# Attention program without a loop on TensorE, expert start moved into attention, second turn replaced by a product

## The chip, the cores and the metric

The kernel runs on one core of one Trainium2 chip. The core has five engines that run their own instruction streams and meet through semaphores: TensorE (PE: matmuls and transposes, into PSUM), VectorE (DVE), ScalarE (ACT), GpSimd (POOL) and SyncE (SP, which here only issues DMAs). The metric is device microseconds (us) of one execution; lower is better. A profiled execution gives a trace with every instruction's start and duration.

## The reference

Three layers, each added to what stood before. `x` and `y` are 128 pairs of 128 tokens.

```
h = _L0_tok_ref(x, y, ...)                       # soft Needleman-Wunsch, gradient with respect to theta
h = h + _L0_attn_ref(_layernorm(h), ...)         # relative-position attention, 8 heads, D = 128
h = h + _L0_ffn_ref(_layernorm(h), ...)
return h

def _L0_ffn_ref(x, ln_g, ln_b, attn_w, attn_b, ...):
    xf = x.reshape(b * s, d)
    normed = (xf - mu) / jnp.sqrt(var + 1e-05) * ln_g + ln_b
    x_attn = normed @ attn_w.T + attn_b + xf
    tok = x_attn.reshape(MICRO_BATCHES, e, t, d)     # rows go to the 8 experts by position
    h = gelu(einsum('meti,ehi->meth', tok, fc1_w) + fc1_b)
    y = einsum('meth,edh->metd', h, fc2_w) + fc2_b
    out = gelu(y.reshape(b * s, d) @ next_w.T + next_b)
    return out.reshape(b, s, d)
```

`x` of the feed-forward layer is already a layer norm, so its `normed` is a norm of a norm: the same centred row times a second factor per row, and then a gain and a bias per column.

## The kernel before, in words

Three stages follow each other, each a block of five programs (one per engine) with a barrier between blocks.

Stage 1 (lines 150 to 555) computes the alignment and stores it to `h_dram`.

Stage 2 (lines 556 to 1250) is attention: 16 rounds `g` of 8 items `b`. For an item, PE turns the softmax input (`turn_s`, L905), forms position and content scores of an item ahead (`scores`, L853), and multiplies with the values (`weighted`, L915). VectorE adds the scores (`add_scores`, L1163) and finds the maximum (L1167), GpSimd subtracts it (`centre`, L754), ScalarE takes the exponential (L1044) and copies position scores out (L1038). Between the items stand pieces of the next round's norm and projections (`turn_x`, L802; `queries`, `keys`, `values`) and of the last round's output (`turn_o`, `project`; the residual add on VectorE, L1181). The helper `rounds` writes rounds 0, 1 and 12 to 15 out and puts 2 to 11 in a loop of two rounds per pass, on every engine. Rows of a round are stored to `h2_dram`, one 512 KB tile per round.

Stage 3 (lines 1253 to 1600) has 16 steps `k`; step k takes expert k // 2 on one 1024-row tile (`s` = k % 2). Before the steps, PE folds `nextT` into all second weights (`fold`, L1425; result `WN`, copied by ScalarE in `keep`, L1494). For a step, VectorE computes mean and variance of the rows `Hn` (L1540, L1544), GpSimd two inverse roots (`pow`, L1384), VectorE the once-normalised rows `XF` (L1555) and the twice-normalised `NN` (L1562). PE turns both (`turn`, L1403), ScalarE copies them out as `XFT` and, with the gain and the bias, as `NT` (L1490). `project` (L1409) multiplies `NT` with `attnT`, VectorE adds `XFT` (`attended`, L1569) and so gives `XA`, the experts' input. In two halves of 512 columns PE then runs `hidden` (L1416) and `second` (L1433) with a gelu on ScalarE between and behind, and `turn_back` (L1442) before the last residual add (`final`, L1576). `turn(k + 1, 0)` stands at the end of a step's first half, `turn(k + 1, 1)` early in its second half, `project(k + 1)` at its end. On VectorE the norm of step k + 2 comes last in step k.

Order is given by the code alone: each engine runs its stream in order, and semaphores (`wait_ge`) hold it.

## Time and profile before

| | us |
|---|---|
| median of 3 runs | 1475.35 (1475.25 to 1476.81) |
| the profiled execution | 1476.14 |
| its span, first to last instruction | 1474.2 |
| stage 1, first instruction to last store's issue | 0 to 445.6 |
| stage 2, first instruction to last store's issue | 449.1 to 1135.8 |
| stage 3, from its first instruction | 1138.5 to 1474.2 |

Busy shares of the whole span are PE 77%, VectorE 73%, ScalarE 51%, GpSimd 32%, and hide three different stages. In the 40 slices of the profile's page the DMA engines are at 8 tenths and more through the middle of attention and at 3 in the expert stage, and GpSimd at 6 and at 1. PE is at 9 in nearly every slice of the expert stage and at 8 in attention. TensorE's granted clock is at full nearly everywhere from 500 us on.

A row of the timeline gives the start, the duration, the engine, the line, the operation, what is written and read, and in brackets how long the engine stood idle before and what ended it. A row of the chain of waits gives start, duration and what the end of the program waited for there. A row of the windows gives the stretch, its length, the busy us (and instructions) of PE, PE's weight loads, VectorE, ScalarE and GpSimd in it, the granted clock (1.00 is 2.4 GHz, 0.50 is 1.2 GHz), the DMA engines' share and GB/s. A row of the groups gives line, engine, operation, shapes and count, then busy us and mean ns of one, then the idle time before them.

### The profile page before, as it was taken

What the parts mean: (1) busy time and instruction counts of PE and PEld (TensorE: products, weight loads), DVE (VectorE), ACT (ScalarE), POOL (GpSimd) and SP (SyncE); (2) the same over time, 40 slices, a digit from 0 to 9 for tenths busy, and PEclk for the clock granted to TensorE, in tenths of its full rate; (3) what the DMA queues carried; (4) which work ended last, traced back from release to release, by engine and by line L of the source; (5) the groups of instructions that cost most, each with busy time, mean ns of one, the idle gap of its engine ahead of it and who ended that gap; (6) DMA issues with size and microseconds to landing.
All of it is one profiled execution on the core that took longest, in us unless ns stands there. A gap on an engine that the chain in (4) does not pass through costs nothing. (4 is left out here: it accounts for less than half of the span.)

```text
span 1474.2 us, 23574 instructions
## 1 busy us (share of the span) xinstructions
PE 1128.1 (77%) x7949; PEld 640.4 (43%) x7949; DVE 1071.9 (73%) x2678; ACT 758.6 (51%) x1122; POOL 469.6 (32%) x304
## 2 busy tenths in 40 slices
PE   5687888600002888888988889888896899999998
PEld 2333333200001455555555556555564544444443
DVE  4899999999994587778778877888764455554452
ACT  5433233300002677777777778777773444444443
POOL 0000000000002566666666676666643111111110
PEclk9999899955555799999999999999999899999999
DMA  4212111024423688888888988888884333333331
GB/s 118 61 58 93 79 58 58 0 86 171 171 114 99 190 242 258 245 244 247 245 238 255 263 251 245 244 255 258 233 241 157 134 115 114 114 113 101 99 109 49
DMA packets 211080, 236.78 MB, mean 161 GB/s; under 512 B 13005, under 2 KB 194765, under 8 KB 209485
## 3 DMA queue, kind: packets, MB, share of 16 engines
q1 hardware_dynamic: 211021, 236.02, 52.2%
q8 instruction: 33, 0.54, 0.2%
q14 instruction: 26, 0.21, 0.0%
HBM read 126.36 MB, written 105.43 MB: 157 GB/s over the span
## 5 line engine op out<-in xcount | busy, mean ns | idle before, releaser
L754 POOL TENSOR_TENSOR S<-S,mx 128x1024 f32<-128x1024 f32 x128 | 242.7, 1896 | 235.5 <-DVE mx L1167 235.5
L1163 DVE TENSOR_TENSOR S<-bank,BD 128x1024 f32<-128x1024 f32 x128 | 156.4, 1222 | 65.8 <-PE bank L853 62.5
L853 PE MATMUL bank<-KTm,QU 32*128 32x256 f32 x1024 | 183.1, 430 | 21.0 <-PE bank L853 20.7
L1038 ACT ACTIVATE FS<-bank 128x1024 f32<-128x1024 f32 x128 | 145.8, 1139 | 98.5 <-PE bank L853 97.0
L853 PE MATMUL bank<-Pm,QV 32*128 32x256 f32 x1024 | 185.2, 435 | 4.1 <-DVE S L1163 1.4
L1167 DVE TENSOR_REDUCE mx<-S 128x8 f32<-128x1024 f32 x128 | 156.2, 1220 | 4.4
L1044 ACT ACTIVATE PT<-bank 128x1024 f32<-128x1024 f32 x128 | 131.3, 1026 | 24.5 <-PE bank L905 21.0
L1520 ACT ACTIVATE HG<-bank,c 128x512 f32<-128x512 f32 x128 | 87.9, 686 | 105.8 <-PE bank L1416 102.5
L726 POOL MEMSET mhalf<- 128x8 f32 x1 | 0.1, 104 | 446.1 <-POOLq L186 446.1
L927 PE MATMUL bank<-ident 128*128 128x512 f32 x4 | 3.8, 1094 | 179.1 <-DVE powbase L1135 179.1
L905 PE MATMUL bank<-ident,S 128*128 128x128 f32 x1024 | 137.0, 277 | 3.1 <-POOL S L754 3.0
L1433 PE MATMUL bank<-HG,W2n 128*128 128x512 f32 x256 | 133.2, 612 | 0.0
L1384 POOL TENSOR_TENSOR rs<-pw,mhalf 128x8 f32<-128x8 f32 x32 | 53.0, 1658 | 249.9 <-DVE pw L1546 238.9
L905 PEld LDWEIGHTS bank<-ident,S 128*128 128x128 f32 x1024 | 114.8, 142 | 40.7 <-issue 40.7
L1416 PE MATMUL bank<-XA,W 128*128 128x512 f32 x256 | 125.7, 593 | 0.1
L853 PEld LDWEIGHTS bank<-KTm,QU 32*128 32x128 f32 x1024 | 79.0, 184 | 73.5 <-PE bank L853 73.0
L1569 DVE SCALAR_TENSOR_TENSOR XA<-bank,fcols,XFT 128x512 f32<-128x512 f32 x32 | 24.0, 751 | 104.2 <-PE bank L1409 102.4
L915 PE MATMUL bank<-PT,Vb 128*32 128x128 f32 x2048 | 82.5, 278 | 21.9 <-DVE On L1174 20.6
L853 PEld LDWEIGHTS bank<-Pm,QV 32*128 32x128 f32 x1024 | 79.9, 186 | 37.9 <-issue 26.0
L1148 DVE TENSOR_SCALAR Y<-Hx,mv,rs 128x128 f32<-128x128 f32 x128 | 48.8, 444 | 48.8 <-POOL rs L736 48.8
L1047 ACT ACT_TABLE_LOAD x1 | 1.3, 1283 | 153.4 <-PEq L186 153.4
L381 ACT ACTIVATE KK<-bank,neg2A 128x512 f32<-128x512 f32 x31 | 21.3, 688 | 114.3 <-PE bank L295 114.3
(191 smaller groups left out, 2347.2 us busy)
## 6 DMA issues: line engine op xcount, KB each, us to landing
f_dram<-FS SPq DMA_DIRECT2D x128, 516.0 KB, 4.5
BD<-f_dram SPq DMA_DIRECT2D x128, 512.0 KB, 5.3
kk_dram<-KK SPq DMA_DIRECT2D x6, 2056.0 KB, 6.3
KK<-kk_dram SPq DMA_DIRECT2D x6, 2056.0 KB, 9.2
h_dram<-late SPq DMA_DIRECT2D x16, 512.0 KB, 3.5
Hx<-h_dram SPq DMA_DIRECT2D x16, 512.0 KB, 6.1
Hr<-h_dram SPq DMA_DIRECT2D x16, 512.0 KB, 6.3
h_dram<-Hr SPq DMA_DIRECT2D x16, 512.0 KB, 6.9
```

The lines of the kernel that those rows point to most:

```text
L754: pool.tensor_tensor(S[b % 4][:, :, :], S[b % 4][:, :, :], mx[:, b % 4, :].unsqueeze(2).to_broadcast([128, HEADS, N]), ALU.subtract).then_ ...
L853: return pe.matmul(bank[:, 2 * r * N:2 * (r + 1) * N], left[rows, :], right[rows, :, :], start=True, stop=True)
L905: last = pe.transpose(psum[2][:, h * N:(h + 1) * N], S[b % 4][:, h, :], ident[:, :])
L915: last = pe.matmul(sums_bank[c * VW:(c + 1) * VW, j * N:(j + 1) * N], Vb[s][:, b, 4 * j + c, :], PT[b % 2][:, 4 * j + c, :], start=True, s ...
L1038: act.activation(FS[b % 4][:, :, 1:N + 1, :].rearrange("p a c z -> p a z c"), psum[0][:, :].rearrange("p (a z c) -> p a z c", a=HEADS // 2 ...
L1044: act.activation(PT[b % 2][:, :, :], psum[2][:, :].rearrange("p (h n) -> p h n", h=HEADS), ACT.Exp, scale=DK ** -0.5).then_inc(s_pe, 1)
L1163: v.tensor_tensor(S[b % 4][:, :, :].rearrange("p (a z) k -> p a z k", z=2), psum[1][:, :].rearrange("p (a z k) -> p a z k", a=HEADS // 2, ...
L1167: v.tensor_reduce(mx[:, b % 4, :], S[b % 4][:, :, :], AX.X, ALU.max).then_inc(s_m, 1)
L1384: pool.tensor_tensor(rs3[:, c, :], pw3[:, c, :], mhalf3[:, :], ALU.pow).then_inc(s_po3, 1)
L1416: pe.matmul(psum[3][:, (c % 2) * 512:(c % 2) * 512 + 512], W1[s][:, c * 128:(c + 1) * 128], XA[s][:, half * 512:(half + 1) * 512], start=T ...
L1433: last = pe.matmul(psum[2][:, 0:512], W2n[s][:, c, :], HG[half][:, c, :], start=(c == 0), stop=(c == FC - 1))
L1520: act.activation(HG[half][:, c, :], psum[3][:, (c % 2) * 512:(c % 2) * 512 + 512], ACT.Gelu, bias=c1[s][:, c:c + 1]).then_inc(s_gl, 1)
```

## The change

Attention, PE: all 16 rounds are written out instead of looped; the other engines keep their loop. The two matmuls that stood ahead of the first turn (L927) go. In their place stand the fold of all experts (now two experts per PSUM bank and copy), a product for `cn`, and a product of `attnT` with the norm's bias column. ScalarE copies the folds out and multiplies the gain into `attnT` once; so gain and bias leave the step. The fc2 weights are loaded at the start of attention, into the four score tiles `S_all`, which are not yet in use.

Attention, last rounds: the rows of steps 0 and 1 are loaded again, their statistics and factors are computed in rounds 14 and 15, `XF` of step 0 is formed in round 14 and turned in round 15, and the first scaled product stands before the last `divide`. SP ends without waiting for the landing of its last store. `H3` is the attention's `Hr`.

Expert steps: the second turn is gone. The second factor of each row (`rs3[:, 1, :]`) is stored to `c_dram` and read back with all 1024 factors in every partition (`cB`). VectorE forms `NT` as `XFT` times `cB` (`scaled`). Since the norm's second factor is then only a column factor of the turned rows, VectorE's order in a step becomes: `moments(k + 2)`, `final` of half 0, `scaled(k + 1)`, `first_norm(k + 2)`, `attended(k + 1)`, `final` of half 1. `project` writes another PSUM bank. `moments_again`, `second_norm` and `rows_once` are the pieces of that norm with their own counts, for steps 0 and 1; `expert` and `expert_folded` load the weights of those steps.

```diff
@@ attention, SP
                     sp.wait_ge(s_hx[0], 16)
+                    sp.dma_start(attnT[:, :], t["attnT"]).then_inc(s_c3, 16)
+                    for part in range(2):
+                        sp.dma_start(W2[:, 4 * part:4 * part + 4, :],
+                                     t["fc2"][4 * part:4 * part + 4, :, :].rearrange("e d h -> d e h")).then_inc(s_w2[part], 16)
                     load(Hx[1], GB, s_hx[1])
...
+                            if isinstance(g, int) and g == NG - 3:
+                                if b == 6:
+                                    rows_again(0)
+                            if isinstance(g, int) and g == NG - 1:
+                                if b == 1:
+                                    put_factors(0)
+                                if b == 2:
+                                    sp.wait_ge(s_nf, 1)
+                                    sp.dma_start(Hn[0][:, :, :].rearrange("p b d -> p (b d)"), h2_dram[1, :, :]).then_inc(s_hn[0], 16)
+                                if b == 3:
+                                    get_factors(0)
+                                if b == 7:
+                                    put_factors(1)
+                            if isinstance(g, int) and g == NG - 2:
+                                if b in (1, 2):
+                                    expert(b - 1)
+                                if b in (3, 4):
+                                    expert_folded(b - 3)
+                                if b == 6:
+                                    rows_again(1)
...
                     sp.wait_ge(s_h2, NG * 2)
+                    sp.wait_ge(s_h2o, (NG - 1) * 16)
                     sp.dma_start(h2_dram[NG - 1, :, :], ...).then_inc(s_h2o, 16)
-                    sp.wait_ge(s_h2o, NG * 16)
@@ attention, GpSimd
+                            if isinstance(g, int) and g == NG - 2 and b in (3, 5):
+                                powers_again((b - 3) // 2)
+                            if isinstance(g, int) and g == NG - 1 and b in (4, 6):
+                                powers_again(2 + (b - 4) // 2)
@@ attention, PE
-                    pe.wait_ge(s_powin, 2)
-                    for _ in range(2):
-                        pe.matmul(psum[2][:, 0:512], ident[:, :], view(ident[:, :], 0, [[0, 4], [1, 128]]), start=True, stop=True)
+                    def fold(e):
+                        if e % 4 == 0:
+                            pe.wait_ge(s_w2[e // 4], 16)
+                        if e >= 4 and e % 2 == 0:
+                            pe.wait_ge(s_wn, e // 2 - 1)
...
+                    def turn_rows():
+                        pe.wait_ge(s_fs, NG * GB)
+                        pe.wait_ge(s_nf, 1)
+                        for b in range(GB):
+                            last = pe.transpose(psum[0][:, b * N:(b + 1) * N], XF[:, b, :], ident[:, :])
+                        last.then_inc(s_tp, 1)
...
+                    for e in range(EXPERTS):
+                        fold(e)
                     turn_x(0, 0)
...
+                            if g == NG - 1 and b == 5:
+                                turn_rows()
...
-                    rounds(pe, round_)
+                    for g in range(NG):
+                        round_(g, g % 2)
@@ attention, ScalarE
+                    act.activation(attnT[:, :], attnT[:, :], ACT.Copy, scale=fcols[:, 0:1]).then_inc(s_ab, 1)
+                    for pair in range(EXPERTS // 2):
+                        keep(pair)
                     apply_x(0, 0)
@@ attention, VectorE (moments_again, second_norm, rows_once: the norm of steps 0 and 1)
+                            if isinstance(g, int) and g == NG - 2:
+                                if b == 1:
+                                    moments_again(0)
+                                if b == 4:
+                                    second_norm(0)
+                                if b == 5:
+                                    rows_once()
+                            if isinstance(g, int) and g == NG - 1:
+                                if b == 2:
+                                    moments_again(1)
+                                if b == 5:
+                                    second_norm(1)
                     rounds(v, round_)
+                    scaled_once()
                     divide(NG - 1, GB - 1)
@@ experts, SP
+                    def put_factors(k):
+                        sp.wait_ge(s_po3, 2 * k + 2)
+                        sp.dma_start(c_dram[k % 2, :, :], rs3[:, 1, :]).then_inc(s_cp, 16)
+                    def get_factors(k):
+                        sp.wait_ge(s_cp, 16 * k + 16)
+                        sp.wait_ge(s_nt, k)
+                        sp.dma_start(cB[:, :], c_dram[k % 2, :, :].rearrange("i b -> (i b)").partition_broadcast(128)).then_inc(s_cb, 16)
...
+                        if k + 2 < NG:
+                            put_factors(k + 2)
+                            get_factors(k + 2)
@@ experts, PE
-                            if half:
-                                turn_back(k, s, 0)
-                                if more:
-                                    turn(k + 1, 1)
+                            if half:
+                                turn_back(k, s, 0)
...
-                                project(k + 1) if half else turn(k + 1, 0)
+                                project(k + 1) if half else turn(k + 1)
@@ experts, ScalarE
-                                if half and more and c == 2:
-                                    copy_nn(k + 1)
@@ experts, VectorE
+                    def scaled(k):
+                        v.wait_ge(s_cb, k * 16 + 16)
+                        v.wait_ge(s_ft, k + 1)
+                        v.tensor_tensor(NT[:, :].rearrange("d (b i) -> d b i", b=GB), XFT[:, :].rearrange("d (b i) -> d b i", b=GB),
+                                        cB[:, :].rearrange("d (i b) -> d b i", b=GB), ALU.mult).then_inc(s_nt, 1)
+                    def first_norm(k, s):
+                        v.wait_ge(s_tp, k)
+                        for b in range(GB):
+                            last = v.tensor_scalar(XF[:, b, :], Hn[s][:, b, :], mv3[:, b, 0:1], rs3[:, 0, b:b + 1], ALU.subtract, ALU.mult)
+                        last.then_inc(s_nf, 1)
...
-                        if more:
-                            norm_again(k + 1, 1 - s)
+                        if not last_two:
+                            moments(k + 2, s, e + 1)
                         final(k, s, e, 0)
+                        if more:
+                            scaled(k + 1)
+                        if not last_two:
+                            first_norm(k + 2, s)
                         if more:
                             attended(k + 1, 1 - s)
                         final(k, s, e, 1)
-                        if not (isinstance(e, int) and e == EXPERTS - 1):
-                            norm(k + 2, s, e + 1)
```

The order of instructions shows it at three places. First PE in the second half of an expert step, before (`GT` is turned by `turn_back`, `NN` by `turn`):

```order
L1416 MATMUL bank<-XA,W 128x512 [waits s_gl,s_xa]
L1416 MATMUL bank<-XA,W 128x512 [waits s_gl]
L1442 MATMUL bank<-ident,GT 128x128 [waits s_gt]
L1442 MATMUL bank<-ident,GT 128x128 x3
L1403 MATMUL bank<-ident,NN 128x128 [waits s_nf]
L1403 MATMUL bank<-ident,NN 128x128 x7
L1433 MATMUL bank<-HG,W2n 128x512 [waits s_gt,s_gl]
```

and after:

```order
L1571 MATMUL bank<-XA,W 128x512 [waits s_gl,s_xa]
L1571 MATMUL bank<-XA,W 128x512 [waits s_gl]
L1587 MATMUL bank<-ident,GT 128x128 [waits s_gt]
L1587 MATMUL bank<-ident,GT 128x128 x3
L1578 MATMUL bank<-HG,W2n 128x512 [waits s_gt,s_gl]
```

The eight transposes of `NN`, with their wait for VectorE, no longer stand between `turn_back` and the second products.

Second VectorE in the expert steps, before, from the last residual add of a step (its output is `H`) on:

```order
L1576 TENSOR_TENSOR H<-bank,H 128x512 [waits s_h30,s_nx]
L1540 BN_STATS st<-Hn 128x6 [waits s_hn0]
L1540 BN_STATS st<-Hn 128x6 x7
L1542 MEMSET idle 128x1 [waits s_v3]
L1544 BN_AGGR mv<-st 128x2 x8
L1546 TENSOR_SCALAR pw<-mv 128x8 [waits s_v3]
L1549 TENSOR_TENSOR rr<-mv,rs 128x8 [waits s_po3]
L1550 TENSOR_TENSOR rr<-rr,rs 128x8 [waits s_v3]
L1551 TENSOR_SCALAR pw<-rr 128x8 [waits s_v3]
L1555 TENSOR_SCALAR XF<-Hn,mv,rs 128x128 [waits s_tp]
L1555 TENSOR_SCALAR XF<-Hn,mv,rs 128x128 x7
L1560 TENSOR_TENSOR rr<-rs 128x8 [waits s_po3]
```

and after, from the same add (`H3` is `Hr` now):

```order
L1688 TENSOR_TENSOR Hr<-bank,Hr 128x512 [waits s_h30,s_nx]
L1652 BN_STATS st<-Hn 128x6 [waits s_hn1]
L1652 BN_STATS st<-Hn 128x6 x7
L1654 MEMSET idle 128x1 [waits s_v3]
L1656 BN_AGGR mv<-st 128x2 x8
L1658 TENSOR_SCALAR pw<-mv 128x8 [waits s_v3]
L1661 TENSOR_TENSOR rr<-mv,rs 128x8 [waits s_po3]
L1662 TENSOR_TENSOR rr<-rr,rs 128x8 [waits s_v3]
L1663 TENSOR_SCALAR pw<-rr 128x8 [waits s_v3]
L1688 TENSOR_TENSOR Hr<-bank,Hr 128x512 [waits s_h31,s_nx]
L1674 TENSOR_TENSOR NT<-XFT,cB 128x1024 [waits s_ft,s_cb]
L1668 TENSOR_SCALAR XF<-Hn,mv,rs 128x128 [waits s_tp]
```

Before, the statistics and both factors are followed at once by `XF`; after, `XF` of that step comes behind the next residual add and the product `NT<-XFT,cB` of the step between.

Third PE at the start of attention, before:

```order
L927 MATMUL bank<-ident 128x512 [waits s_powin,s_c2]
L927 MATMUL bank<-ident 128x512
L802 MATMUL bank<-ident,Xn 128x128 [waits s_xn]
L802 MATMUL bank<-ident,Xn 128x128 x3
L807 MATMUL bank<-XT,wqkvT 128x512 [waits s_xt]
```

and after:

```order
L1065 MATMUL bank<-c,nextT 128x8 [waits s_c2]
L1067 MATMUL bank<-fcols,attnT 128x1 [waits s_c3]
L1052 MATMUL bank<-nextT,S_all 128x128 [waits s_w20]
L1052 MATMUL bank<-nextT,S_all 128x128 x15
L1052 MATMUL bank<-nextT,S_all 128x128 [waits s_wn,s_w21]
L1052 MATMUL bank<-nextT,S_all 128x128 x7
L1052 MATMUL bank<-nextT,S_all 128x128 [waits s_wn]
L1052 MATMUL bank<-nextT,S_all 128x128 x7
L922 MATMUL bank<-ident,Xn 128x128 [waits s_xn]
L922 MATMUL bank<-ident,Xn 128x128 x3
L927 MATMUL bank<-XT,wqkvT 128x512 [waits s_xt]
```

The 32 fold matmuls and their waits for weights and copies stand ahead of the first turn of `Xn`, where the two matmuls with `ident` stood.

## Rows read from the trace of the kernel before

**Rows 1.** Windows: a looped round, an unrolled one, round 14, round 15.

```profile
579.23:619.48 40.25, 36.12 (x394) 23.55 (x394) 32.34 (x80) 30.89 (x46) 25.88 (x16) 1.00 0.85 250
981.50:1021.40 39.90, 35.79 (x394) 23.59 (x393) 32.23 (x80) 30.82 (x46) 25.89 (x16) 1.00 0.87 252
1061.30:1099.60 38.30, 35.62 (x393) 23.33 (x392) 24.16 (x35) 30.61 (x47) 17.49 (x9) 1.00 0.84 244
1099.60:1135.40 35.80, 28.17 (x318) 19.55 (x318) 22.22 (x35) 15.88 (x22) 15.60 (x8) 1.00 0.56 166
```

**Rows 2.** Chain of waits at the expert stage's entry: start us, us, what.

```profile
1141.32 6.39 DMA W<-fc_in
1147.75 5.70 PE bank L1425 x32
...
1154.33 3.72 PE bank L1425 x32
...
1160.21 1.98 PE bank L1409 x4
...
1162.28 1.96 PE bank L1416 x4
```

**Rows 3.** Timeline of PE, one expert step.

```profile
1198.70 1.88 PE L1409 MATMUL bank<-NT,attnT 128*128 128x512 f32 x4
...
1206.27 2.07 PE L1433 MATMUL bank<-HG,W2n 128*128 128x512 f32 x4
1208.83 1.09 PE L1403 MATMUL bank<-ident,XF 128*128 128x128 f32 x8 [0.49 <-DVE XF L1555]
...
1216.22 2.07 PE L1433 MATMUL bank<-HG,W2n 128*128 128x512 f32 x4
1218.13 1.88 PE L1409 MATMUL bank<-NT,attnT 128*128 128x512 f32 x4
```

**Rows 4.** Chain of waits through the norm of an expert step.

```profile
1182.47 1.55 DVE st L1540 x8
...
1184.99 1.65 POOL rs L1384
...
1187.24 2.06 DVE XF L1555 x8
...
1190.49 1.72 PE bank L1416 x4
...
1192.65 0.87 PE bank L1403 x8
```

**Rows 5.** Timeline at the border of attention and expert stage.

```profile
1135.44 0.35 SPq L721 DMA_DIRECT2D h_dram<-Hr  x1
1138.48 0.82 SPq L1329 DMA_DIRECT2D Hn<-h_dram  x2
```

**Rows 6.** Timeline at the start of attention.

```profile
467.28 1.65 ACT L1002 ACTIVATE Xn<-Y,nb,rs 128x128 f32<-128x128 f32 x4 [16.91 <-POOL nb L742]
...
468.98 0.66 PE L802 MATMUL bank<-ident,Xn 128*128 128x128 f32 x4
```

**Rows 7.** Windows at the start of attention.

```profile
468.00:476.00 8.00, 5.33 (x22) 2.21 (x21) 2.49 (x16) 6.40 (x14) 0.00 (x0) 0.93 0.22 67
476.00:499.50 23.50, 21.21 (x79) 10.52 (x78) 11.87 (x37) 10.93 (x14) 10.56 (x9) 0.50 0.57 170
```

**Rows 8.** DMA issues of the whole run: count, KB each, median us to landing.

```profile
Hn<-h_dram SPq DMA_DIRECT2D x16, 512.0 KB, 4.4
...
g<-ln_g_in SPq DMA_DIRECT2D x1, 64.0 KB, 3.1
```

**Rows 9.** Prices: one row of the timeline, two of groups by line.

```profile
442.36 1.22 DVE L544 TENSOR_TENSOR late<-big_b,Tb 128x1024 f32<-128x1024 f32 x1
...
L1044 ACT ACTIVATE PT<-bank 128x1024 f32<-128x1024 f32 x128 | 131.3, 1026 | 24.5 <-PE bank L905 21.0
...
L1148 DVE TENSOR_SCALAR Y<-Hx,mv,rs 128x128 f32<-128x128 f32 x80 | 29.9, 435 | 32.5 <-POOL rs L736 32.5
```

339 lines of the change are left out of this document (181 added, 158 removed).

## The prediction

> **What bounds the kernel now.** I read the windows by round first. In the middle of the attention stage a looped round lasts 40.25 us and an unrolled one 39.90; TensorE (PE) is busy 36.1 and 35.8 us of them, VectorE 32, ScalarE 31, GpSimd 26 [rows 1], so PE's own stream sets the round. The same view shows the last two rounds emptier: round 14 (38.3 us) has 24 us of VectorE work instead of 32, since there is no later round to normalise, and in round 15 PE is busy only 28 of 35.8 us, a chain through all engines.
>
> Then the chain of waits across the entry of the expert stage. Reading its rows down, nothing runs beside the chain that could end first: the fc2 weights land 6.39 us after issue, the fold of all experts takes 5.70 + 3.72 us of PE, and the first product with attnT starts at 1160.21, the first `hidden` at 1162.28 [rows 2]. The attention stage had issued its last store at 1135.44, and the new stage's first instruction came at 1138.48 [rows 5]. So 27 us pass between two busy stages.
>
> Last, one expert step on PE's timeline. Two bursts of the second product look alike, but from the one at 1206.27 the next burst starts 2.56 us later and from the one at 1216.22 it starts 1.91 us later [rows 3]. The difference, 0.65 us, is the wait for XF, which the first of them names. The chain shows where it comes from: statistics, pow on GpSimd and XF run one behind the other from 1182.47 to 1189.3 while PE gets through its half step [rows 4]. Nearly all else in the step touches; from one `project` to the next, 1198.70 to 1218.13, it is 19.43 us [rows 3].
>
> **The change part by part.**
>
> *Expert step.* The eight transposes of NN go: 0.87 us, the row at 1192.65 [rows 4]. The XF wait goes as well (0.65), because `first_norm` for step k+2 now stands in step k, behind `turn(k+1)`, so XF is ready half a step early. What comes instead is on VectorE: one 128x1024 product of two SBUF tiles, 1.22 us by the nearest row [rows 9], in place of eight tensor_scalars. What is late next? Count from the end of XF's turn, about 1209.8: two `hidden` take 1.72 [rows 4], `turn_back` follows, its residual add ends near 3.3, the product near 4.6, XF near 6.8; PE reaches `project` at 1218.13 now [rows 3], 8.4 later, and without NN at 7.5. That is 2.9 us of slack for the product; if its strided reading doubled it to 2.4 us it would still hold. ScalarE loses its copy of NN and is off the path. So the step is 19.43 - 0.87 - 0.65 = 17.91 us, and 15 of the 16 steps have it: 15 x 1.52 = **-22.8 us**. Bounds: -13 if the XF wait merely moves to the product (0.87 alone), -26 if another 0.2 us of wait for the gelus goes too.
>
> The factors travel through DRAM: 4 KB out, then 512 KB spread over the partitions, into one buffer. The get for step k+2 waits for the product of k+1, and behind it on SP's queue stand the next rows and weights. It is issued near 13 us of one step and needed near 13 us of the next. A plain 512 KB load lands in 4.4 us, and 64 KB made of one vector spread over 128 partitions in 3.1 [rows 8]; I take 5 us, hidden by 17.9 us of PE work. Cost zero.
>
> *Entry of the expert stage.* Fold, first statistics, first XF, its turn and the first scaled product all move into attention, and SP no longer waits at the end for the landing of the last store. The stage then begins with `project(0)`. Its start lies between 1135.8 (issue over) and 1138.5 (as now) [rows 5]; I take 1136.5. From project to `hidden` is 2.07 us as before [rows 2], so 1138.6 instead of 1162.28: **-23.7 us** (bounds -21.7 to -24.4). The H3 rows land some 6 us in and are wanted 10 us in.
>
> *Rounds 14 and 15.* These receive the moved work. Statistics to pow input 2.5 us, the pow 1.65, XF 2.1 [rows 4], the latter three per norm. Round 14 then has about 29.5 us of VectorE, still below the 32.2 of an ordinary round, which takes 39.9: between 0 and +1.6, I take +1. Round 15 runs as a chain, so 2.5 us of statistics and 0.6 of second norm stand nearly in full in it, PE's eight turns and ScalarE's copy hide, the product hides in the wait for the last sums: +3, bounds 0 and +6. Together **+4**.
>
> The Trainium skill, "SBUF — State Buffer", section "Who interferes with whom", says that a VectorE instruction with two SBUF inputs and a GpSimd one that reads SBUF block each other for the whole instruction. That speaks against placing such work beside the centring on GpSimd. Rows agree for the neighbour case: Y's tensor_scalars take 435 ns on average in the loop [rows 9], against some 260 for XF where GpSimd rests (2.06 us for eight) [rows 4]. By it `rows_once` would cost 1.4 us more in round 14; the +1.6 bound covers that.
>
> *Attention's loop.* Ten looped rounds become unrolled on PE only. A wholly unrolled round is 0.35 us shorter [rows 1]. As PE is the bound, I give PE all of it: 10 x 0.35 = **-3.5 us**; if it belonged to the engines still looped, 0.
>
> *Start of attention.* Here the fold stands in front of `turn_x(0, 0)` on PE, and its four copies in front of `apply_x` on ScalarE. Now Xn starts at 467.28 and takes 1.65 us, its turn at 468.98 [rows 6]. The fc2 load is issued near 454, when the first rows are in; with the 6.4 us of today's landing its first half is there near 460. Fold 5.7 + 3.7 us [rows 2] ends near 469.4, the last copy (128x1024 from PSUM, 1.03 [rows 9]) near 470.5, Xn near 472: **+3**. Bounds: +1 if the weights land two us sooner; +7 if all 64 matmuls run as slowly as the first ones. The clock is the unknown. The granted clock was 0.93 in 468 to 476, after PE's warm-up, then 0.50 (the 1.2 GHz level) to 499.5, although PE was busy 21.2 of 23.5 us [rows 7]. If the fold keeps it at 2.4 GHz, up to half of 21.2 us, less what other engines hold, say 8 us, comes back; if it falls sooner, the 5.3 busy us of 468 to 476 double.
>
> "TensorE: Matmul & The Clock Gate" of the Trainium skill, section "Why this matters for your kernels", advises to warm up with matmuls and to leave no idle gap between bursts. The fold does the first, and the wait for copies and Xn behind it breaks the second. No row shows this kernel with both; by the gap alone the start would be +8 instead of +3.
>
> *Sum:* -22.8 - 23.7 + 4 - 3.5 + 3 = -43.0 us. The profiled execution took 1476.14 us (span 1474.2 and 1.94 around it), so 1433.1 there; the median of the runs is 0.8 below that execution: **1432 us**.
>
> **The rivals.**
>
> - *Clock kept at the start.* PE's eight busy us of fold speak for it, the idle stretch behind them and the half clock of a 90% busy PE [rows 7] against. 1432 - 8 = 1424.
> - *The tail or the start swallows more*: round 15 at +6, the fold at +8, no gain from the loop: 1432 + 3 + 5 + 3.5 = 1443. For it: round 15 is a chain, statistics, two pows, a turn and a product are put in it; against: each engine has gaps there.
> - *The wait only moves.* The scaled product comes late for `project`, since on VectorE it stands behind statistics, pow and the residual add: 15 x 0.65 = 10 us lost, 1442. Against it the 2.9 us of slack.
> - *The broadcast becomes the step* (the other side). One buffer makes a loop: product, issue, landing, product. With 1.2 + 0.5 us around it, a landing of L gives a step of L + 1.7 once L is over 16.2 us. The change as a whole breaks even when the steps eat the other terms: 17.91 + 43.0/15 = 20.8 us, so L = 19 us for 512 KB, and beyond it the kernel is slower: L = 20 gives 1432 + 15 x 3.8 = 1489. For it: weights and rows queue behind that get; against it the 3.1 and 4.4 us landings [rows 8].
> - *The change doesn't do what it says:* if the first project still waits for its scaled rows at the stage's start, the -23.7 shrinks. The product is issued ahead of the last `divide` where VectorE idles, so at most some 3 us: 1435, inside the forecast.
>
> **How the numbers follow.** Forecast 0.62 (own range 1426 to 1439); clock kept 0.12; tail or start 0.12; the wait moved 0.10; broadcast 0.04, of which 0.03 above the old time. To hold 8 in 10 the range takes in part of the lower and of both upper cases: 1421 to 1446. A change of under 0.2% (3 us) can't be told from none here. Every case but the broadcast stays 30 us below the old time: faster 0.96, same 0.01, slower 0.03.
>
> **What would show it.** In the changed profile: steps of 17.9 us between `project` bursts and no wait named XF; the product's start well before `project`, with its own wait short; first `hidden` within 3 us of the stage's start; rounds 2 to 11 at 39.9 us; round 14 under 39.9 and round 15 some 3 us longer; the first turn_x near 472, and a clock of 0.50 behind it. The forecast is wrong if the product waits for cB, if the steps stay above 18.5 us, or if the clock of the first 30 us of attention differs.

## The result, and the profile after

The changed kernel takes 1438.22 us (median of 4 runs, 1436.58 to 1439.64) against 1476.01 before (4 runs, 1475.25 to 1476.81): a ratio of 0.9744, 95% interval 0.9727 to 0.976. The prediction was 1432 us with a range of 1421 to 1446. In the profiled executions the span fell from 1474.2 to 1437.1 us. Cut at the same events in both traces (first and last `divide` of a round, first `project`), the 37.1 us lie here:

| stretch | before | after | difference | predicted |
|---|---|---|---|---|
| stage 1, to the first instruction of attention | 449.08 | 447.20 | -1.9 | 0 |
| from there to the first `divide` | 55.71 | 58.32 | +2.6 | +3 |
| rounds 0 to 13 | 561.55 | 561.69 | +0.1 | -3.5 |
| round 14 | 38.44 | 39.30 | +0.9 | +1 |
| round 15, to its last `divide` | 25.56 | 31.59 | +6.0 | +3 |
| last `divide` to first `project` | 29.87 | 6.13 | -23.7 | -23.7 |
| first `project` to the end | 313.99 | 292.87 | -21.1 | -22.8 |

Stage 1 runs the same code in both kernels; over all profiled executions of this study the first instruction behind it came between 447.2 and 450.7 us, so its -1.9 is scatter. The prediction counts the entry to the first `hidden`, the row here to the first `project`; from `project` to `hidden` it expects 2.07 us before and after.

Windows of the changed kernel: a round that only TensorE (PE) has unrolled, one that all engines have, round 14, round 15.

```profile
706.70:746.91 40.21, 35.87 (x392) 23.52 (x392) 32.20 (x80) 30.80 (x47) 25.89 (x17) 1.00 0.86 250
979.50:1019.39 39.89, 35.78 (x396) 23.60 (x396) 32.22 (x81) 30.79 (x46) 25.89 (x17) 1.00 0.86 252
1067.21:1106.51 39.30, 36.31 (x400) 23.53 (x404) 30.12 (x65) 29.25 (x43) 20.73 (x11) 1.00 0.93 279
1106.51:1138.10 31.59, 23.73 (x248) 17.29 (x245) 23.22 (x49) 12.73 (x18) 16.89 (x9) 0.89 0.60 183
```

The first row still has the 40.2 us of a looped round in [rows 1]: PE's loop was not what cost 0.35 us. The last row has 23.2 us of VectorE and a clock of 0.89. Round 15 between the same events in the kernel before, then in two kernels below that run the changed kernel's attention code for this round (e7, e2):

```profile
1104.78:1130.34 25.56, 20.51 (x244) 14.11 (x241) 16.04 (x26) 12.08 (x18) 13.71 (x7) 1.00 0.59 179
...
1109.12:1138.96 29.84, 22.41 (x248) 15.97 (x245) 23.05 (x49) 12.75 (x18) 16.91 (x9) 0.94 0.61 192
...
1105.59:1138.56 32.97, 25.31 (x248) 17.99 (x245) 22.88 (x48) 12.74 (x18) 16.91 (x9) 0.84 0.59 177
```

VectorE does 7.2 us more in the changed round, and the round is 6.0 us longer. Two things make it so. One is VectorE's new work, part of it in 8-column instructions beside GpSimd's large ones, on the timeline of the changed kernel:

```profile
1112.15 2.36 POOL L868 TENSOR_TENSOR Hr<-Hr,bout 128x1024 f32<-128x1024 f32 x1
1112.92 1.62 DVE L1361 TENSOR_SCALAR pw<-mv 128x8 f32<-128x8 f32 x1
...
1126.56 1.90 POOL L863 TENSOR_TENSOR S_all<-S_all,mx 128x1024 f32<-128x1024 f32 x1 [3.24 <-DVE mx L1329]
1126.84 1.64 DVE L1365 TENSOR_TENSOR rr<-mv,rs 128x8 f32<-128x8 f32 x1
1128.51 0.17 DVE L1366 TENSOR_TENSOR rr<-rr,rs 128x8 f32<-128x8 f32 x1
```

An 8-column instruction takes 0.17 us; the two that begin inside a GpSimd instruction end when it ends (1114.54 against 1114.51, 1128.48 against 1128.46). In e4 and e7, where GpSimd's instruction begins earlier in the round, the first of them lasts 1.38 and 1.25 us, again to within 0.03 us of GpSimd's end. `rows_once` in round 14 is stretched too: 3.25 us instead of the 2.06 of [rows 4].

The Trainium skill, "SBUF — State Buffer", section "Who interferes with whom", has the rule that fits: VectorE and GpSimd share one pair of ports, and where both need them the second to ask waits for the whole instruction of the first. These rows agree, with 1.45 us more on VectorE per collision.

The other is TensorE's clock, which was at the 1.2 GHz level from 1118.3 to 1121.8 and from 1132.0 to 1135.4 us. PE's turn of the softmax input near the end of the round, in the changed kernel and then in the kernel before:

```profile
1133.42 1.94 PE L1025 MATMUL bank<-ident,S_all 128*128 128x128 f32 x8 [0.52 <-POOL S_all L863]
...
1126.54 1.06 PE L905 MATMUL bank<-ident,S 128*128 128x128 f32 x8 [0.45 <-POOL S L754]
```

Cut at the `divide` of each item, the changed round falls 2.2 us behind over the statistics, 1.3 over the first slow stretch, 1.3 over the norm and 1.2 over the second. In the slow stretches PE's own bursts are 1.4 and 1.0 us longer, so my estimate is 3.5 us for VectorE's work, collisions included, and some 2.3 for the clock. e7 agrees: with one slow stretch instead of two its round 15 is 1.8 us shorter (0.4 of it by the shorter collision), and e2, with 10.2 us at the low level, is 1.4 longer.

The chain of waits at the entry of the expert stage, which answers to [rows 2]:

```profile
1143.94 0.28 issue
1144.23 3.75 PE bank L1564 x4
1147.98 2.32 PE bank L1571 x4
```

Load and fold are gone from the entry: PE (L1564 is `project`, L1571 `hidden`) stands behind nothing but its own issue. The last store was issued at 1143.20 and PE began at 1144.23, 0.7 us after that issue was over (0.34 us long), where before the new stage came 2.7 us after it [rows 5]. But the first `project` takes 3.75 us instead of 1.98. The windows there:

```profile
1142.00:1144.00 2.00, 0.37 (x4) 0.18 (x2) 0.69 (x1) 0.46 (x1) 0.00 (x0) 0.56 0.00 0
1144.00:1146.00 2.00, 1.77 (x2) 0.84 (x3) 0.00 (x0) 0.00 (x0) 0.00 (x0) 0.50 1.00 346
...
1150.00:1152.00 2.00, 2.00 (x5) 0.87 (x5) 2.00 (x11) 0.92 (x2) 0.00 (x0) 1.00 0.21 61
```

The granted clock had fallen to the 1.2 GHz level at the thin end of attention and was back at 1150, so the first step took 19.86 us, the second 17.81.

One step on PE's timeline, which answers to [rows 3]:

```profile
1181.90 1.88 PE L1564 MATMUL bank<-NT,attnT 128*128 128x512 f32 x4
...
1189.48 2.07 PE L1578 MATMUL bank<-HG,W2n 128*128 128x512 f32 x4
1191.38 1.04 PE L1556 MATMUL bank<-ident,XF 128*128 128x128 f32 x8
...
1197.85 2.07 PE L1578 MATMUL bank<-HG,W2n 128*128 128x512 f32 x4
1199.75 1.02 PE L1564 MATMUL bank<-NT,attnT 128*128 128x512 f32 x2
```

From `project` to `project` it is 17.85 us (the last row, a `project` too, is cut short by the end of the view); the turn now starts 1.90 us after the burst, as `project` does, and no wait for XF stands in brackets. VectorE beside it:

```profile
1177.38 2.01 DVE L1674 TENSOR_TENSOR NT<-XFT,cB 128x1024 f32<-128x1024 f32 x1
1179.30 2.14 DVE L1668 TENSOR_SCALAR XF<-Hn,mv,rs 128x128 f32<-128x128 f32 x8
1182.96 1.61 DVE L1681 SCALAR_TENSOR_TENSOR XA<-bank,abias,XFT 128x512 f32<-128x512 f32 x2 [1.53 <-PE bank L1564]
```

The product takes 2.01 us, not 1.22, and still ends 2.5 us before `project`.

At the start of attention, timeline and windows in place of [rows 6, 7]:

```profile
468.37 1.64 ACT L1147 ACTIVATE Xn<-Y,nb,rs 128x128 f32<-128x128 f32 x4
470.06 1.12 PE L922 MATMUL bank<-ident,Xn 128*128 128x128 f32 x4 [2.65 <-ACT Xn L1147]
```

```profile
468.00:476.00 8.00, 4.20 (x9) 1.90 (x9) 0.47 (x2) 6.13 (x15) 0.00 (x0) 0.61 0.14 42
476.00:499.50 23.50, 20.35 (x86) 9.09 (x87) 11.53 (x49) 12.10 (x15) 8.62 (x6) 0.62 0.49 146
```

Counted from the stage's start the turn is 22.86 us in, against 19.90 before: the 3 us of the sum. The clock falls sooner (0.61 for 0.93) and is back sooner (0.62 for 0.50). The advice against idle gaps in the Trainium skill, "TensorE: Matmul & The Clock Gate", section "Why this matters for your kernels", fits the sooner fall, behind a gap of 2.65 us; the +8 us that I had set beside it did not come.

### The profile page after: what moved, and what is told of

Its sections match the earlier page's. It is cut to its first block and busy times, and to the rows that moved or that the text cites. A ratio compares the mean times of both kernels' runs of the same rounds, so it can differ in the third digit from the quotient of the medians.

```text
span 1437.1 us, 22913 instructions
## 1 busy us (share of the span) xinstructions
PE 1110.3 (77%) x7819; PEld 629.9 (44%) x7819; DVE 1069.9 (74%) x2550; ACT 738.9 (51%) x1104; POOL 468.8 (33%) x303
## 5 line engine op out<-in xcount | busy, mean ns | idle before, releaser
L863 POOL TENSOR_TENSOR S_all<-S_all,mx 128x1024 f32<-128x1024 f32 x128 | 242.7, 1896 | 235.3 <-DVE mx L1329 235.3
L1325 DVE TENSOR_TENSOR S_all<-bank,BD 128x1024 f32<-128x1024 f32 x128 | 156.3, 1221 | 58.0 <-PE bank L973 54.4
L973 PE MATMUL bank<-KTm,QU 32*128 32x256 f32 x1024 | 181.6, 427 | 22.8 <-PE bank L973 20.8
L1329 DVE TENSOR_REDUCE mx<-S_all 128x8 f32<-128x1024 f32 x128 | 156.2, 1220 | 4.4
L1189 ACT ACTIVATE PT<-bank 128x1024 f32<-128x1024 f32 x128 | 131.0, 1024 | 27.0 <-PE bank L1025 23.4
L1025 PE MATMUL bank<-ident,S_all 128*128 128x128 f32 x1024 | 138.0, 278 | 4.7 <-POOL S_all L863 4.6
L1025 PEld LDWEIGHTS bank<-ident,S_all 128*128 128x128 f32 x1024 | 115.3, 142 | 42.4 <-issue 41.7
L1571 PE MATMUL bank<-XA,W 128*128 128x512 f32 x256 | 126.2, 595 | 0.0
L1542 POOL TENSOR_TENSOR rs<-pw,mhalf 128x8 f32<-128x8 f32 x28 | 45.8, 1636 | 207.4 <-DVE pw L1658 196.8
L1035 PE MATMUL bank<-PT,Vb 128*32 128x128 f32 x2048 | 82.8, 279 | 24.2 <-DVE On L1336 23.7
L1688 DVE TENSOR_TENSOR Hr<-bank,Hr 128x512 f32<-128x512 f32 x32 | 22.0, 686 | 89.2 <-PE bank L1587 89.2
```

The lines of the kernel that those rows point to most:

```text
L863: pool.tensor_tensor(S[b % 4][:, :, :], S[b % 4][:, :, :], mx[:, b % 4, :].unsqueeze(2).to_broadcast([128, HEADS, N]), ALU.subtract).then_ ...
L973: return pe.matmul(bank[:, 2 * r * N:2 * (r + 1) * N], left[rows, :], right[rows, :, :], start=True, stop=True)
L1025: last = pe.transpose(psum[2][:, h * N:(h + 1) * N], S[b % 4][:, h, :], ident[:, :])
L1035: last = pe.matmul(sums_bank[c * VW:(c + 1) * VW, j * N:(j + 1) * N], Vb[s][:, b, 4 * j + c, :], PT[b % 2][:, 4 * j + c, :], start=True, s ...
L1189: act.activation(PT[b % 2][:, :, :], psum[2][:, :].rearrange("p (h n) -> p h n", h=HEADS), ACT.Exp, scale=DK ** -0.5).then_inc(s_pe, 1)
L1325: v.tensor_tensor(S[b % 4][:, :, :].rearrange("p (a z) k -> p a z k", z=2), psum[1][:, :].rearrange("p (a z k) -> p a z k", a=HEADS // 2, ...
```

## The experiments

The kernels ran in three groups (e1 to e4, e5 to e8, e9 to e11), each on one chip with runs of the kernel before. Times of the kernels made from the changed one scatter by some 4 us up or down between runs; what is smaller is read from stretches of the trace.

**PE's loop put back.**

```diff
-                    for g in range(NG):
-                        round_(g, g % 2)
+                    rounds(pe, round_)
```

> The changed kernel with rounds 2 to 11 of attention looped again on TensorE, as they were before the change. My prediction gave the unrolling 3.5 us (0.35 in each of ten rounds). The trace of the changed kernel has these rounds at 40.21 to 40.29 us all the same, so the theory now: the 0.35 us belongs to the engines that are still looped, and this kernel takes the time of the changed one, within 2 us, rounds 2 to 11 at 40.2. Rival (the prediction): TensorE's loop did cost something that another thing in the changed kernel eats: then these rounds rise to 40.55 and the time by 3.5 us.

Measured: 1485.93 us (6 runs, 1481.84 to 1488.54), ratio to before 1.0063 (1.005 to 1.0076). Both expectations missed by far: with the loop, the change as a whole would have been 0.6% slower than the kernel before. Rounds 3, 5, 7 and 9, each with a jump back of the two-round loop at its end, take 50.3 to 51.8 us, rounds 2, 4, 6 and 8 40.2. PE's timeline at the first turn, and the instruction queue of the whole run (packets, MB):

```profile
664.20 0.47 PE L1025 MATMUL bank<-ident,S_all 128*128 128x128 f32 x1 [3.65 <-issue]
669.16 1.75 PE L1025 MATMUL bank<-ident,S_all 128*128 128x128 f32 x7 [4.49 <-issue]
```

```profile
q8 instruction: 69, 1.13, 0.3%
```

PE waits for nothing but its own issue, twice: 8.1 us, and the clock is low behind it (0.47 us for one turn). The queue of the kernel before shows 33 packets and 0.54 MB. 36 packets more are 9 for each of four turns: code is fetched anew. From 650 to 980 us, which holds the four turns, the kernel before moves no packet of this queue, this one 33. Fetching alone is not the price: the changed kernel, whose rounds are written out, moves 26 packets in that stretch (58 in the run), and between 500 and 1000 us PE has no wait over 1.5 us in it, against two at each of the four turns here.

**All engines unrolled.**

```diff
 def rounds(eng, body):
-                body(0, 0)
-                body(1, 1)
-                with eng.Fori(1, NG // 2 - 2) as it:
-                    ...
-                for g in range(NG - 4, NG):
+                for g in range(NG):
                     body(g, g % 2)
```

> The changed kernel with the ten looped rounds of attention written out on all five engines instead of on TensorE alone. Theory: rounds 2 to 11 fall from 40.25 to the 39.85 us of rounds 1, 12 and 13, ten times 0.4: 3.5 to 4 us less in all. Rival: rounds 2 to 11 differ from 1, 12 and 13 by something else than looping (their place in the stage): then nothing moves, within 1 us.

Rounds 2 to 11 take 39.89 to 39.92 us, and rounds 0 to 13 together 558.30 against 561.69: the 3.4 us are there, and they belong to the loops of the other four engines. Which of them was not tried. The median, 1439.24 (1432.95 to 1441.91; ratio 0.9749, 0.9731 to 0.9767), does not show them within its scatter; in the profiled execution round 15 alone, at a clock of 0.84, took 1.4 us of them back.

**The second group's norm in round 14.** `moments_again(1)`, `second_norm(1)` and their powers move to round 14; `mv3`, `pw3` and `rs3` get a second copy.

```diff
                             if isinstance(g, int) and g == NG - 2:
                                 ...
+                                if b == 2:
+                                    moments_again(1)
                                 ...
+                                if b == 6:
+                                    second_norm(1)
-                            if isinstance(g, int) and g == NG - 1:
-                                if b == 2:
-                                    moments_again(1)
-                                if b == 5:
-                                    second_norm(1)
```

> The changed kernel with the statistics, powers and second norm of the second row group moved from round 15 to round 14 (three small tiles doubled for it); the factor transfers, the turn of XF and its copy stay in round 15. Theory: the VectorE work in round 15's chain (3.9 us from 1110.58 to 1114.46, of which 1.5 us is one stretched 8-column instruction, and 2.1 us from 1126.84 to 1128.9, again 1.5 stretched) and the pow between two centres on GpSimd made round 15 6.8 us longer; without them it falls from 35.7 to 30.5 (28.8 before the change), round 14 stays under 39.9, and the kernel gains 4 to 5 us. Rival: the extra transfers on SyncE's queue and TensorE at 1.2 GHz made it longer: then round 15 stays above 34 us and the gain is under 2 us.

Windows of its rounds 14 and 15:

```profile
1070.03:1110.45 40.42, 35.83 (x396) 23.24 (x396) 35.56 (x85) 29.00 (x43) 23.84 (x13) 1.00 0.90 262
1110.45:1136.75 26.30, 21.36 (x252) 15.01 (x249) 17.92 (x27) 12.98 (x19) 13.72 (x7) 1.00 0.68 207
```

Round 15 falls by 5.3 us to 26.30, 0.7 above before, with the factor transfers, the turn and the copy still in it; round 14 takes 1.1 of it. So the norm's share on VectorE and its powers brought the price into the round, and the transfers that stayed did not. The clock went with it: it is at full here, as in all four profiles without this norm in round 15 (the kernel before, e3, e6, e9), and at 1.2 GHz for 3.4 to 13.7 us of the round in all nine with it. So e3 doesn't tell the norm's own time from the clock's. The two stretched instructions come again in round 14, where the round hides most of them. Round 14 ends above 39.9, against the expectation. The median (1439.48, 1435.39 to 1443.4; 0.9761, 0.9747 to 0.9775) does not show the gain.

**Dummy products at the end of attention.**

```diff
                     project(NG - 1, 0)
+                    keep_warm(3)
                     turn_o(NG - 1, 1)
+                    keep_warm(3)
                     project(NG - 1, 1)
+                    keep_warm(6)
```

> The changed kernel with twelve dummy 128x128 products of the identity on TensorE in the waits of the last four bursts of attention (3 + 3 + 6). Theory: the first project and the first expert step run partly at the 1.2 GHz level (granted clock 0.50 in 1144 to 1148, 0.73 in 1148 to 1150, 1.00 after) since TensorE had been thinly busy in the 6 us before; with the dummies the clock is up at the first project or soon after, its two products take half of their 3.75 us, the first step falls from 19.86 to 18 to 18.5, and the kernel gains 1.5 to 3.5 us. Rival: the clock rises as late as before, or the dummies stand in the chain: 0, or 1 to 2 us slower.

The first step takes 17.78 us and the first `project` 1.96, as hoped, but the time is 1439.97 (0.9758, 0.9746 to 0.9771). The dummies cannot be given the credit: the profiles of seven kernels without these dummies (e3, e5, e7 to e11) have the first step at full clock as well, three (the changed kernel, e1, e2) at half. What decides it stays open.

**The loop's place.** The kernel of e1, and the kernel before, each with waits that are already met put ahead of attention on PE; two of them go into one instruction, so 127 and 129 instructions.

```diff
+                    for _ in range(254):
+                        pe.wait_ge(s_c3, 16)
                     for e in range(EXPERTS):
                         fold(e)
```

```diff
+                    for _ in range(258):
+                        pe.wait_ge(s_c2, 16 * NC2)
                     pe.wait_ge(s_powin, 2)
```

> The kernel of e1 (TensorE's rounds 2 to 11 looped again) with 127 more instructions that only wait for a semaphore already reached, on TensorE ahead of the fold, where it waits for weights anyway. The whole computation is the same. Theory from e1's trace: its four turns of the loop cost 10 to 11 us each, and the instruction queue moved 36 packets more than in the kernel before (69 against 33), 9 per turn: the loop's code is fetched again at each turn because it lies on one 256-instruction block more than before. Counted in the compiled code, TensorE's loop has 1672 instructions and starts at 2899 before (83 past a multiple of 256, so on 7 blocks) and at 3028 in e1 (212 past, on 8). With the shift it starts at 3155, again 83 past, on 7: then the turns cost nothing, rounds 2 to 11 take 40.25, the queue moves 33 to 35 packets, and the time falls from 1486 to that of the changed kernel, 1438 within 3. Rival: looping costs 10 us a turn in the changed kernel for another reason (the longer other streams, the W2 tile in S): then it stays at 1486.

> The kernel before the change with 129 instructions on TensorE, ahead of attention where it waits, that only wait for a semaphore already reached. The computation is the same and nothing else is moved. Theory of the blocks: TensorE's loop then starts at 3028, 212 past a multiple of 256 as in e1, lies on 8 blocks instead of 7, and each of its four turns is fetched again: 4 x 10 to 12 us, 1476 + 46 = 1522 us, and 36 packets more on the instruction queue (69). Rival: the place of the code has no effect, and what e1 lost came from the change: 1476 to 1480.

The kernel before, shifted, takes 1521.39 us (4 runs, 1520.68 to 1524.23; 1.0317, 1.0297 to 1.0338), 1 us from the expectation. Its timeline at the first turn, and its instruction queue:

```profile
662.48 0.47 PE L905 MATMUL bank<-ident,S 128*128 128x128 f32 x1 [4.03 <-issue]
667.16 1.76 PE L905 MATMUL bank<-ident,S 128*128 128x128 f32 x7 [4.22 <-issue]
```

```profile
q8 instruction: 70, 1.15, 0.3%
```

The same two waits as in e1, in a kernel with none of the change. The kernel of e1, shifted, has them no more: rounds 2 to 11 take 40.1 to 40.4 us, rounds 0 to 13 together 561.99, and the queue is back at

```profile
q8 instruction: 33, 0.54, 0.2%
```

Its time, 1450.55 (1448.14 to 1452.83; 0.9836, 0.9817 to 0.9855), misses the 1438: the first `divide` comes 67.02 us into the stage instead of 58.32, so the 127 instructions held the fold up by 8.7 us, where I had thought PE idle. Less these it is 1441.9. So the place of PE's loop in the code decides between nothing and 45 us, in both kernels. 0.54 MB in 33 packets are 16.4 KB to a packet, 256 instructions if each has 64 bytes: the blocks that e5's expectation counts in. By its counts the loop of 1672 instructions turned without a packet where it lay on 7 blocks, and with 9 packets a turn where it lay on 8 (why 9 and not 8 is not shown). Two places were tried in two kernels; that it is the eighth block, and nothing else about the second place, is read from the packets.

The Trainium skill, "Runtime: NRT & Kernel Launch", section "Instruction fetch mechanics", tells of an instruction memory of 128 KiB for PE that is refilled in blocks of 16 KiB, and of a stall where a branch goes to a block no longer held. That agrees with the packets and the stall; its window of two blocks does not, since a jump back over more than six blocks cost nothing in the kernel before.

**The second turn put back as a dummy (e7); the product computed twice (e8).** The dummy turns stand at the end of the step, where those of `NN` stood behind `turn_back`.

```diff
+                            if more and half:
+                                pe.wait_ge(s_ft, k + 2)
+                                for b in range(GB):
+                                    pe.transpose(psum[0][:, b * N:(b + 1) * N], ident[:, :], ident[:, :])
                             if more:
                                 project(k + 1) if half else turn(k + 1)
```

```diff
                         v.wait_ge(s_ft, k + 1)
+                        v.tensor_tensor(NT2[:, :]..., XFT[:, :]..., cB[:, :]..., ALU.mult)
                         v.tensor_tensor(NT[:, :]..., XFT[:, :]..., cB[:, :]..., ALU.mult).then_inc(s_nt, 1)
```

> The changed kernel with eight transposes more on TensorE in each expert step, of the identity into the free bank, where the kernel before turned NN. Theory of the prediction: TensorE's stream is the step, so each step gets 0.87 us longer (17.85 to 18.72) and the kernel 13 us. Rival: a chain through ScalarE and VectorE sets the step, and the gain of the step came from the wait for XF alone: then the steps stay within 0.2 us of 17.85 and the kernel within 3 us.

> The changed kernel with the product of XFT and the factors computed twice in each of 15 expert steps (first into a tile that nobody reads). Read from a step of the changed kernel: the product ends 2.5 us before project starts, XF behind it ends 1.5 us before VectorE's next instruction is released. Theory: the 2.01 us more are hidden but for 0.5 us, which XA then comes later: steps of 18.3 to 18.4, 7 to 8 us on the kernel. Rival 1: the product is on the path: 2.0 a step, 30 us. Rival 2: hidden wholly, as TensorE has work enough: 0 within 2 us.

The turns make each step 18.72 us, 0.87 more, and the kernel 1453.95 (1450.74 to 1455.88; 0.9858, 0.9837 to 0.988): PE's stream is the step. Its timeline:

```profile
1198.28 2.07 PE L1578 MATMUL bank<-HG,W2n 128*128 128x512 f32 x4
1200.18 1.04 PE L1610 MATMUL bank<-ident 128*128 128x128 f32 x8
```

The second product makes the steps 18.0 to 18.2 us (the first and the last a little less), 0.2 to 0.3 more, and the kernel 1443.12 (1441.06 to 1444.36; 0.9783, 0.9765 to 0.9802). Of 2.01 us on VectorE nearly all is hidden, a little more than I had read from the trace:

```profile
1158.36 2.01 DVE L1675 TENSOR_TENSOR NT<-XFT,cB 128x1024 f32<-128x1024 f32 x1
1160.28 2.02 DVE L1677 TENSOR_TENSOR NT<-XFT,cB 128x1024 f32<-128x1024 f32 x1
1162.20 2.15 DVE L1669 TENSOR_SCALAR XF<-Hn,mv,rs 128x128 f32<-128x128 f32 x8
1164.25 1.42 DVE L1684 SCALAR_TENSOR_TENSOR XA<-bank,abias,XFT 128x512 f32<-128x512 f32 x2
```

XA no longer waits: it follows XF directly.

**Both gains together.** The edits of e2 and e3 in one kernel.

> The changed kernel with both edits that e2 and e3 pointed to: attention's rounds written out on all engines, and both groups' statistics and norms in round 14. Theory: they add up. Rounds 1 to 14 give 3 us (the loops' 3.4 less the 1.1 that round 14 takes on, as in e2 and e3), round 15 gives 5: about 7 us under the changed kernel, 1431, if the first project's clock and the token loop of the first stage come out alike. Rival: the two take from the same slack: 4 us or less.

1431.36 us (5 runs, 1430.87 to 1435.84), ratio 0.9713 (0.9699 to 0.9727): faster than the kernel before, below the changed kernel's 0.9744 (0.9727 to 0.976) with intervals that touch. The number is as expected, but not all the parts are. Windows of round 14 and round 15:

```profile
1064.39:1106.12 41.73, 37.35 (x397) 24.03 (x396) 35.55 (x86) 29.01 (x43) 23.92 (x13) 0.96 0.88 259
1106.12:1132.68 26.56, 21.37 (x252) 15.02 (x249) 17.90 (x28) 12.98 (x19) 13.71 (x7) 1.00 0.67 204
```

Rounds 0 to 13 give 2.9 us and round 15 gives 5.0, round 14 takes 2.4, where 1.1 was expected. That its span is 7.8 us shorter than the changed kernel's is also the first step at full clock (2.1) and a start 1.2 us shorter, less 1.3 us of stage 1, none of which the edits explain: the edits show 5.5 of the 7 us expected, and that the time met 1431 is in part luck.

**No rest between fold and attention.**

```diff
                         fold(e)
+                    pe.wait_ge(s_wn, 3)
+                    stay_warm(3, 512)
                     turn_x(0, 0)
+                    stay_warm(3, 128)
                     queries(0, 0)
+                    stay_warm(3, 128)
```

> The changed kernel with three dummy products of 512 columns behind the fold, and three of 128 columns each behind the first turn_x and the first queries, so that TensorE doesn't rest between fold and attention. In the changed kernel the granted clock was 1.00 in the fold's second half (464 to 468), 0.73 in 468 to 472, where TensorE worked 1.1 of 4 us, and 0.50 from 472 to 492. Theory (the rival 'clock kept at the start' of the prediction): without the rest the clock stays at 2.4 GHz through 472 to 492, and the first divide comes 4 to 8 us sooner than 58.3 us after the stage's start. Rival: it falls all the same, as it did before the change behind a warm-up (0.93 in 468 to 476, then 0.50 with TensorE 90% busy): 0, or 1 us slower by the dummies.

Windows of the start of attention:

```profile
468.00:476.00 8.00, 6.54 (x32) 3.68 (x32) 1.70 (x9) 6.82 (x15) 0.00 (x0) 1.00 0.18 54
476.00:499.50 23.50, 20.97 (x85) 10.43 (x84) 12.67 (x44) 11.34 (x15) 10.48 (x8) 0.56 0.55 168
```

The clock stays up to 476 (1.00 against 0.61 in the changed kernel) and falls behind it, with PE 89% busy, as the rival said and as before the change [rows 7]. The first `divide` comes 56.69 us into the stage, 1.6 sooner than in the changed kernel; e9, without these dummies, has 57.12. The time is 1439.26 (1435.41 to 1444.02; 0.9764, 0.9748 to 0.9779). No gain that can be told.

**Factors stored by batch row.**

```diff
-    c_dram = nc.dram_tensor("c_dram", (2, N, GB), f32).ap()
+    c_dram = nc.dram_tensor("c_dram", (2, GB, N), f32).ap()
...
-                        sp.dma_start(c_dram[k % 2, :, :], rs3[:, 1, :])...
+                        sp.dma_start(c_dram[k % 2, :, :].rearrange("b i -> i b"), rs3[:, 1, :], ...)...
...
-                                        cB[:, :].rearrange("d (i b) -> d b i", b=GB), ALU.mult)...
+                                        cB[:, :].rearrange("d (b i) -> d b i", b=GB), ALU.mult)...
```

> The changed kernel with the factors stored by batch row instead of by token, so that VectorE reads them in one run of 1024 instead of with a step of 8 elements; the transfer out then consists of single 4-byte elements. Theory: the product took 2.01 us and not the 1.22 of my sum because of the step; here it takes 1.2 us. The steps stay at 17.85, as the product is hidden, and the time within 2 us. Rival: 2.01 is the price of a product of two tiles beside GpSimd or with this output: then it stays near 2.0. Second rival: the 4-byte transfer comes late and the product waits for cB: steps above 18.

The product and, for the next but one step, the store and the get of the factors, on the timeline:

```profile
1382.51 1.22 DVE L1674 TENSOR_TENSOR NT<-XFT,cB 128x1024 f32<-128x1024 f32 x1 [5.30 <-DMA cB<-c_dram]
...
1387.24 0.43 SPq L1501 DMA_DIRECT2D c_dram<-rs  x1
1397.18 0.33 SPq L1506 DMA_DIRECT2D cB<-c_dram  x1
```

Issues of this kernel, then of the changed one (count, KB each, median us to landing):

```profile
cB<-c_dram SPq DMA_DIRECT2D x16, 512.0 KB, 5.5
c_dram<-rs SPq DMA_DIRECT2D x16, 4.0 KB, 10.2
```

```profile
cB<-c_dram SPq DMA_DIRECT2D x16, 512.0 KB, 3.5
c_dram<-rs SPq DMA_DIRECT2D x16, 4.0 KB, 1.4
```

The product takes 1.22 us: the step of 8 elements was what made it 2.01. But the second rival holds: the 4 KB written as single elements land after 10.2 us instead of 1.4, the get waits for them, the product for the get, and the steps take 19.2 to 20.7 us from the sixth on. Round 15 of attention, which stores and gets factors too, took 37.74 us, 6.2 more than in the changed kernel. In all it is 1466.94 us (1465.36 to 1468.32; 0.994, 0.9925 to 0.9956).

## Why the prediction was right, and which steps were not

The time lies in the range, 6 us above the forecast. The two largest terms, the step and the entry, came in the size and by the mechanism forecast. Two smaller terms, the loop and round 15, failed; both stand in the rival "the tail or the start swallows more", and the result lies between the forecast and that rival's 1443.

- **Expert step**: right, 17.85 us for 17.91. e7 shows the 0.87 us on PE, the trace the XF wait gone. The product was mis-sized, 1.22 for 2.01, since a row with contiguous reading was taken for one that reads with a step (e11). Its bound of 2.4 and the slack held: twice the product cost 0.2 to 0.3 us a step (e8). (The 8.4 us of the slack's count are 8.3 by the rows it names; nothing hangs on it.)
- **Broadcast**: right that it hides, by a landing of 3.5 us in the median. The loop through the one buffer is real: e11 stretched the store and its steps became that loop, at 10.2 + 5.5 us of landings, less than the 16.2 I had set as its threshold. The store's landing, the powers and SP's queue belong to that loop too, and I had left them out.
- **Entry**: right in what goes (-23.7 to `project`). Missed: the first step can begin at 1.2 GHz, which cost 2.1 us in the profiled execution; the first `hidden` came 3.75 us behind the first `project`, not 2.07.
- **Rounds 14 and 15**: the step "+3" for round 15 failed, at +6.0, the end of its bound. By the cuts at the `divide`s the statistics and the norm cost some 3.5 us for the 3.1 that I gave them. The rest, some 2.3 us, is PE at 1.2 GHz, which the sum does not have for this round at all. e3 shows 5.3 of the 6.0 to go with this norm and its powers, the clock with them; the split is read from the traces, not tried, and why the clock falls there stays open. I had priced a collision with GpSimd for `rows_once` alone (1.4 us there, 1.2 measured); the two in round 15 lengthen VectorE's work by 2.9 us, and how much of that is hidden was not tried.
- **Attention's loop**: the step "as PE is the bound, I give PE all of it" failed. The 0.35 us per round belongs to the other engines' loops (e2): 3.5 us of the 6 that the forecast was too low by, and the prediction's own "if it belonged to the engines still looped, 0". Behind it lies what I did not see at all: the fold moves PE's loop by 129 instructions to a place where each turn costs 10 to 12 us (e1, e5, e6). Unrolling PE gains nothing against before, and saves 48 us against the same change with a loop (1485.93 against 1438.22).
- **Start of attention**: right, +2.6 for +3, and its clock rival was rightly held unlikely: e10 kept PE busy and the clock fell. But the prediction named a different clock in these 30 us as a sign of being wrong, and it did differ (0.61 and 0.62 for 0.93 and 0.50): it fell sooner and was back sooner, and that the two nearly cancel was not foreseen.

From 43.0 to the 37.1 us measured: loops 3.6 less, rounds 14 and 15 2.9, the first step and smaller differences of the steps 1.7; the start gave 0.4 more and stage 1's scatter 1.9.

## What to carry to other kernels

A loop's price is not in its body: when code is added ahead of a large loop, look at the instruction queue's packets and at waits for "issue" at its turns, and compare with the kernel before. Work moved into an emptier stretch is priced by that stretch's chain, small instructions of VectorE beside large ones of GpSimd by the end of these, and TensorE's bursts by the clock granted there. A product that replaces eight small instructions costs by how it reads; a layout that makes it read better can cost more in the transfer that feeds it.

## What was not expected of the hardware

- A loop of 1672 PE instructions turned for free at one place in the code and cost 10 to 12 us a turn 129 instructions further on, with 36 to 37 instruction packets more in the run.
- 4 KB written to DRAM as 1024 single elements took 10.2 us to land, in runs of 8 elements 1.4 us.
- An 8-column VectorE instruction lasted 1.62 to 1.64 us instead of 0.17, up to the end of the GpSimd instruction beside it.
- In round 15 of attention TensorE's clock was at 1.2 GHz for 3.4 to 13.7 us in all nine profiles with the second group's norm there, and at 2.4 GHz throughout in the four without.
- The clock at the first `project` was at 1.2 GHz in three of the ten profiled kernels without dummies at attention's end, and at 2.4 GHz in seven.
